# Top-32 attention: the kept softmax weights as a difference of two exponentials, and another order of the attention slots around the expert GELU

### What is the reference?

```python
# first experts, per sample: two chosen experts, exact GELU twice
h = gelu(einsum('bsd,edh->ebsh', x, w1) + b1)
eo = gelu(einsum('ebsh,eho->ebso', h, w2) + b2)
out = einsum('ebso,be->bso', eo, g)
# attention: 8 samples, 192 tokens, 8 heads of 16
S = einsum('bhqd,bhkd->bhqk', Q, K) / sqrt(16)
A = softmax(S, axis=-1)                    # over all 192 keys
vals, idx = top_k(A, 32)                   # only the 32 largest of a row are kept,
tkA = zeros_like(A).at[bi, hi, qi, idx].set(vals)   # not normalised again
values = einsum('bhqk,bhkd->bhqd', tkA, V)
return values @ W_o.T
```

### Which lines change?

The mask leaves the kernel. ScalarE computes a second set of exponentials, of `rest`, in which the 32 kept scores are a huge negative number, so that their exponential is zero. GpSimd subtracts it from the first set (what is left are the kept ones), and multiplies the difference by the inverse sum in a second operation, for all three tiles. VectorE keeps the inverse of the sums, now between rounds 0 and 1. On ScalarE, in the window behind a GELU block the exponentials come first, and the second exponentials of pair n-1 wait for VectorE's last round on it. The second sample's experts go to window 3 instead of 2, its projections move ahead of the scores of window 5, and the second expert's output goes to a PSUM bank of its own, so that its matmuls don't wait for the first one's GELU.

```diff
-                return 0 if f == 1 else NP * f - 6
+                return {1: 0, 2: 3}.get(f, NP * f - 6)
...
+            eo_ps = [ln_ps, hid_ps[0]]
...
-                        wait(pe, c_eo, 2 * b + k)
                         for j in range(NJ):
-                            last = pe.matmul(ln_ps[:, 0:T], ew[:, k, W1W + j * P:W1W + (j + 1) * P],
+                            last = pe.matmul(eo_ps[k][:, 0:T], ew[:, k, W1W + j * P:W1W + (j + 1) * P],
...
                     def queries(b):
+                        pe.wait_ge(c_eo, 2 * b + 2)
                         pe.wait_ge(p_xn, b + 1)
...
+                    def rest_exps(b, p):
+                        n = 4 * b + p
+                        for i in range(NT):
+                            act.wait_ge(d_top, OPS * n + 21 + i + 1)
+                            act.activation(exr[:, p, i, :], rest[:, p, i, :], ACT.Exp, scale=SCALE,
+                                           bias=nbias[:, p, i:i + 1]).then_inc(c_r, 1)
...
                     def window(n):                                   # ScalarE
+                        if batch_at(n, 1):
+                            exps(*divmod(n, NP))
+                        if n:
+                            rest_exps(*divmod(n - 1, NP))
                         if n >= 2:
                             copy_turned(*divmod(n - 2, NP))
                         qkv = batch_at(n, 2)
-                        if qkv == 1:
+                        if qkv in (1, 2):
                             exps(*divmod(n, NP))
                             copy_qk(qkv)
                         for m in scores_at(n):
                             copy_scores(*divmod(m, NP))
-                        if qkv != 1:
+                        if qkv not in (1, 2) and not batch_at(n, 1):
                             exps(*divmod(n, NP))
...
-                            if rnd == 2 and between:                 # VectorE
+                            if rnd == 1 and between:
                                 between()
...
-                    def mask(b, p, nd=ND):
+                    def inverse(b, p):
                         n = 4 * b + p
                         dve.wait_ge(c_e, 3 * n + 3)
                         dve.reciprocal(rz[:, p, :], zsum[:, p, :]).then_inc(d_rz, 1)
-                        for i in range(nd):
-                            dve.wait_ge(d_rz, n + 1)
-                            dve.wait_ge(d_top, OPS * n + 21 + i + 1)
-                            dve.tensor_scalar(keep[:, p, i, :], rest[:, p, i, :], NEG, rz[:, p, i:i + 1],
-                                              ALU.is_equal, ALU.mult).then_inc(d_keep, 1)
...
-                    def kept(b, p, parts=range(NT), nd=ND):          # GpSimd
+                    def kept(b, p):
-                        for i in parts:
-                            if i >= nd:
-                                wait_alone(pool, d_top, OPS * n + 21 + i + 1)
-                                wait_alone(pool, d_rz, n + 1)
-                                pool.tensor_scalar(keep[:, r, i, :], rest[:, r, i, :], NEG, rz[:, r, i:i + 1],
-                                                   ALU.is_equal, ALU.mult).then_inc(p_keep, 1)
+                        for i in range(NT):
                             if p < NP - 1:
                                 wait(pool, s_tpb, n - NP + 1)
-                            if i < nd:
-                                pool.wait_ge(d_keep, ND * n + i + 1)
-                            else:
-                                wait_alone(pool, p_keep, (NT - ND) * n + i - ND + 1)
-                            pool.tensor_tensor(prob[:, r, i, :], keep[:, r, i, :], ex[:, r, i, :], ALU.mult)\
+                            wait_alone(pool, c_r, 3 * n + i + 1)
+                            pool.tensor_tensor(prob[:, r, i, :], ex[:, r, i, :], exr[:, r, i, :], ALU.subtract)\
+                                .then_inc(p_diff, 1)
+                            wait(pool, d_rz, n + 1)
+                            wait_alone(pool, p_diff, 3 * n + i + 1)
+                            pool.tensor_tensor(prob[:, r, i, :], prob[:, r, i, :],
+                                               rz[:, r, i:i + 1].to_broadcast([P, T]), ALU.mult)\
                                 .then_inc(p_prob, 1)
```

More of the change, by code:

```diff
@@ L722, in build @@
             QR = T - P
-            p_keep = asem("p_keep")
-            ND = 2
             OPS = 24
@@ L747, in build @@
             rz = ab("rz", [P, NP, NT])
-            keep = ab("keep", [P, NP, NT, T])
+            exr = ab("exr", [P, NP, NT, T])
             prob = ab("prob", [P, NP, NT, T])
@@ L762, in build @@
                                   "ptcopy01", "ptcopy2", "ocopy", "product"))
-            (d_top, d_rz, d_keep) = (asem(n) for n in ("top", "rz", "keep"))
+            d_top, d_rz, c_r, p_diff = (asem(n) for n in ("top", "rz", "exprest", "difference"))
             (p_nb, p_prob, p_xn, p_h3, p_g, p_weo, p_h2) = (asem(n) for n in (
@@ L899, in turn @@
                         if experts:
-                            pe.wait_ge(c_eo, 2 * experts + 2)
+                            pe.wait_ge(c_eo, 2 * experts + 1)
                         if normed:
@@ L943, in window @@
                             pair_scores(*divmod(m, NP))
-                        if n >= 2 and qkv != 1:
+                        if n >= 2 and qkv not in (1, 2):
                             weigh(*divmod(n - 2, NP))
-                        if qkv and qkv > 1:
+                        if qkv and qkv > 2:
                             queries(qkv)
@@ L1009, in output @@
                         act.wait_ge(s_eo, 2 * b + k + 1)
-                        act.activation(eo[:, k, :], ln_ps[:, 0:T], ACT.Gelu,
+                        act.activation(eo[:, k, :], eo_ps[k][:, 0:T], ACT.Gelu,
                                        bias=ew[:, k, XW - 1:XW]).then_inc(c_eo, 1)
@@ L1131, in _ @@
                             act_copy_turned(act, 0, 8)
+                    rest_exps(B - 1, 3)
                     copy_turned(B - 1, 2)
@@ L1166, in mask @@
                         dve.reciprocal(rz[:, p, :], zsum[:, p, :]).then_inc(d_rz, 1)
-                        for i in range(nd):
-                            dve.wait_ge(d_rz, n + 1)
-                            dve.wait_ge(d_top, OPS * n + 21 + i + 1)
-                            dve.tensor_scalar(keep[:, p, i, :], rest[:, p, i, :], NEG, rz[:, p, i:i + 1],
-                                              ALU.is_equal, ALU.mult).then_inc(d_keep, 1)
                     def window(n):
-                        top(*divmod(n, NP), (lambda: mask(*divmod(n - 1, NP))) if n else None)
+                        top(*divmod(n, NP), (lambda: inverse(*divmod(n - 1, NP))) if n else None)
                     dve.wait_ge(s_cwr, 1)
@@ L1181, in _ @@
                         window(n)
-                    mask(B - 1, 3, NT)
+                    inverse(B - 1, 3)
                 @block.gpsimd
@@ L1188, in bias @@
                         for i in range(NT):
-                            wait(pool, c_e, 3 * (n - NP) + i + 1)
+                            wait(pool, c_r, 3 * (n - NP) + i + 1)
                             wait_alone(pool, d_top, OPS * n + i + 1)
@@ L1256, in _ @@
                         window(n)
-                    kept(B - 1, 3, nd=NT)
+                    kept(B - 1, 3)
                     residual(B - 1)
```

### What does the profiler show before the change?

The page is one execution under the profiler, slowest core; times in us unless marked ns, Lnnn a source line. Parts: engine busy times, 40 slices in busy tenths (PEclk is TensorE's granted clock), DMA queues, the critical chain, the costliest instruction groups (busy, mean ns, idle before and its releaser), DMA issues. The chain is left out here.

```text
span 750.0 us, 17466 instructions
## 1 busy us (share of the span) xinstructions
PE 512.4 (68%) x4711; PEld 403.8 (54%) x4712; DVE 467.3 (62%) x2391; ACT 375.8 (50%) x1620; POOL 181.0 (24%) x352
## 2 busy tenths in 40 slices
PE   4566666666666666666366787977878775650796
PEld 1255555555555555553345565656655653440696
DVE  3455555555555555555238689989899899932342
ACT  4345555555555455555336556566666663520363
POOL 3300000000000000000024435544545454426143
PEclk9655555555555555557586868677896895655799
DMA  4190000000000000000111101010101000002231
GB/s 148 55 330 4 0 0 0 0 0 0 0 0 0 0 0 0 0 0 0 56 58 57 58 1 58 0 58 2 58 15 46 0 2 0 2 1 77 75 91 43
DMA packets 14623, 24.30 MB, mean 32 GB/s; under 512 B 3392, under 2 KB 8640, under 8 KB 14448
## 3 DMA queue, kind: packets, MB, share of 16 engines
q1 hardware_dynamic: 13248, 20.96, 8.9%
q0 software_dynamic: 1184, 2.83, 1.1%
q10 hardware_dynamic: 144, 0.00, 0.0%
HBM read 18.45 MB, written 5.32 MB: 32 GB/s over the span
## 5 line engine op out<-in xcount | busy, mean ns | idle before, releaser
L492 PE MATMUL bank<-h,wh 128*128 128x8 f16 x2304 | 93.3, 171 | 92.6 <-DVE h L434 92.6
L492 PEld LDWEIGHTS bank<-h,wh 128*128 128x128 f16 x2304 | 76.8, 105 | 112.7 <-DVE h L434 112.6
L479 PE MATMUL bank<-xn_in,wi 128*128 (+1 forms) x392 | 120.3, 401 | 3.0 <-PEq L150 3.0
L448 ACT ACTIVATE sig_ig<-bank 128x16 f32<-128x16 f32 x192 | 35.3, 184 | 136.1 <-PE bank L492 136.1
L425 DVE SCALAR_TENSOR_TENSOR cell<-sig_ig 128x8 f32<-128x8 f32 x192 | 32.5, 169 | 112.8 <-ACT sig_ig L448 112.8
L479 PEld LDWEIGHTS bank<-xn_in,wi 128*128 128x128 f32 x392 | 98.6, 312 | 4.6 <-issue 4.5
L1159 DVE MATCH_REPLACE8 rest<-m,rest 128x192 f32<-128x192 f32 x288 | 95.6, 342 | 0.0
L1154 DVE MAX8 m<-rest 128x8 f32<-128x192 f32 x288 | 83.6, 345 | 0.0
L558 POOL MEMSET ones<- 8x128 f32 x1 | 0.2, 194 | 300.1 <-POOLq L368 300.1
L1209 POOL TENSOR_TENSOR prob<-keep,ex 128x192 f32<-128x192 f32 x96 | 55.3, 590 | 38.6 <-DVE keep L1171 33.9
L434 DVE TENSOR_TENSOR_SCAN h<-mul,add 128x40 f16<-128x40 f32 x192 | 46.5, 242 | 19.4 <-ACT add L463 0.4
(11 more groups left out here) (230 smaller groups left out, 1074.5 us busy)
## 6 DMA issues: line engine op xcount, KB each, us to landing
ew<-expert SPq DMA_DIRECT2D x16, 258.0 KB, 2.8
xw<-expert SPq DMA_DIRECT2D x1, 4112.0 KB, 13.9
ew<-expert SPq DMA_DIRECT2D x16, 256.5 KB, 3.3
scr_x<-blank SPq DMA_DIRECT2D x1, 2441.5 KB, 20.1
xs<-scr_x SPq DMA_DIRECT2D x19, 128.5 KB, 2.1
tw<-tokw SPq DMA_DIRECT2D x1, 512.0 KB, 3.9
x_sb<-xT SPq DMA_DIRECT2D x1, 512.0 KB, 4.7
h_in<-txtT SPq DMA_DIRECT2D x1, 512.0 KB, 6.5
```

The costliest lines, as they stand in the source:

```text
L479: pe.matmul(o, wi[:, j * P:(j + 1) * P], xn_in[:, cols], start=(j != 2), stop=False, skip_group_check=True)
L492: mm = pe.matmul(gate_out(j, k, q * B, (q + 1) * B), wh[w][:, j * P:(j + 1) * P], h16[:, :, part], start=False, stop=False, skip_group_che ...
```

### How long did it take before?

| | before |
|---|---|
| time, median of 3 | 755.09 us (751.33 to 757.0) |
| the profiled execution: its time, its span | 751.96 us, 750.0 us |
| VectorE (DVE), busy of the span | 467.3 us (62%) |
| ScalarE (ACT), busy of the span | 375.8 us (50%) |
| GpSimd (POOL), busy of the span | 181.0 us (24%) |
| TensorE (PE), busy of the span | 512.4 us (68%) |
| 540 to 600 us, DVE busy | 19.89, 19.93, 17.82 us of each 20 |
| 540 to 600 us, ACT busy | 13.68, 12.83, 11.88 us of each 20 |
| 540 to 600 us, POOL busy | 9.23, 12.42, 8.86 us of each 20 |

### Did it help?

The kernel now needs 1.8% more time.

The changed kernel takes 767.56 us (median of 4 runs, 761.73 to 771.25) where the kernel before took 753.44 us beside it: a ratio of 1.018, with a 95% interval of 1.013 to 1.023. It is about 14 us slower. The profiled execution took 768.22 us and has a span of 766.3 us, against 751.96 us and 750.0 us before.

A forecast was written before the change was run, and what follows sets the result against it. The prediction took VectorE to bound the kernel where the change acts, with all 32 windows one after the other. Its terms summed as 755 - 15 - 11 + 2 = 731 us, range 719 to 747.

The forecast's parts named there:

- a longer tail: After the last window: exponentials and six GpSimd operations take some 2 us more than masks and products did.
- First step: VectorE's windows: the two masks leave, 0.46 us in each of 32 windows, about 15 us saved.
- Second step: VectorE's wait for row sums behind seven GELU blocks: about 12 of 23 us remain, 11 saved.
- The sooner inverse: VectorE's inverse of the row sums, wanted one round (1.8 us) earlier, so some wait stays at each of seven blocks.
- Third step: Each window: ScalarE gets at most 1.1 us, GpSimd's six operations take 3.5 us; both fit into 7.25 us on average.
- The other side: Around seven GELU blocks ScalarE and GpSimd set the window: 5 us more wait each, 766 us; slower by over 1% 0.08.

### Why was the prediction wrong?

The prediction was 731 us, from 755 - 15 (the masks leave VectorE) - 11 (less waiting behind GELU) + 2 (a longer tail). The kernel came out at 767.56 us against 753.44 us beside it, 1.018 times (1.013 to 1.023).

In what follows a window is one pair of heads in the pipeline, 32 in all; a GELU block is the place in ScalarE's list where one sample's experts are done, in most of the stage every four windows; a period is the time from one GELU block to the next. VectorE's wait for the row sums is its wait for ScalarE's first exponentials, ahead of the inverse.

**The main cause.** The change moved work from VectorE, whose time around the GELU blocks was worth nothing, into ScalarE's list, whose length there counts, and put ScalarE's first exponentials where they cost some 10 us. From one GELU block to the next the time is set by ScalarE's in-order list together with its waits for TensorE, not by VectorE. The change lengthens that list by 12 second exponentials in four windows: ScalarE's work in a period goes from 21.0 to 25.0 us, the mean period from 33.0 to 36.3 us, and four periods make 12 of the 16.3 us between the two traces. Its idle time in a period is waiting for TensorE's next result (42.0 us in 138 us; for VectorE 1.4 us), which the added work hardly covered (11.3 us idle in a mean period, 12.1 before). With the difference of exponentials alone, without the reordering, the kernel took 760.02 us, 1.011 times (1.007 to 1.014) the kernel before. With the second exponentials cut to 8 of 192 columns the changed kernel took 759.55 us, about 8 us less, for 13.7 us less work on ScalarE. With the first exponentials put back behind the copies it took 757.98 us, about 10 us less. The two savings overlap: the whole loss is 14 us.

**First step, the one that failed: "VectorE bounds the kernel where the change acts", so each microsecond taken from a window shortens the stage, 15 us.** The windows did shorten where VectorE does not wait, from 7.71 to 7.11 us, by more than the 0.46 us that the step counted. But the kernel before with its two VectorE masks cut to 8 columns, 6 us less work for VectorE, took 751.8 us, 0.999 times (0.997 to 1.001) as long, and VectorE's wait for the row sums grew by 5.3 us. Only in the last eight windows, behind the last GELU block, did a saving show: with VectorE's masks cut short, eight windows took 56.7 us there instead of 58.2. Around the GELU blocks the 15 us were worth close to nothing. The step took two stretches in which VectorE was busy 19.9 of 20 us for the rule; but VectorE also waited 23.3 us, for ScalarE, in the same stage, and an engine that waits in most of the periods is only as fast as what it waits for. In a period of the kernel before, VectorE was busy 31.2 of 34.3 us and ScalarE 21.0: the busier one was not the one that paced.

The Trainium skill, "Perfetto Trace Analysis", section "Identifying the Most-Contended Engine", says that the engine with the highest occupancy is the most contended one and is to be optimized first. By that rule VectorE (62% of the span, ScalarE 50%) was the engine to relieve; here the kernel in which only VectorE's masks were cut short measured 0.999 times the time before, and the measurement decides.

**Second step: exponentials first behind a GELU block save 11 of the 23 us for which VectorE waited for the row sums.** The wait rose to 56.6 us, in 17 places. The kernel before with the new order alone, its masks kept, measured 752.45 us, 0.998 times (0.995 to 1.001). In the changed kernel the place of the exponentials even costs: with them put back behind the copies the kernel took 757.98 us, about 10 us less. The three exponentials had stood where ScalarE must wait for TensorE (the weighing of the values, then the matmul of the centring); moved ahead, they leave it idle there, 13.3 us in the stage against 1.3 before and 2.2 with them put back. TensorE's part changes too: behind the GELU blocks it waits up to 3.55 us for the turned weights, 0.79 us before, and its weighing and centring then take 2.2 to 2.4 us at all of the last six blocks, at a granted clock of 0.50 to 0.56, against 1.00 at most of them before. In the kernel before they took 1.37 us at five of those six, and with the exponentials put back 1.4 to 1.7 us at five. That microsecond is part of ScalarE's wait. The sooner inverse, which the prediction counted as a loss of 1.8 us at each block, cost nothing that shows: with the inverse one round later the changed kernel took 766.41 us, and its periods had the same two lengths to 0.01 us (37.26 and 34.40 us; 37.25 and 34.39 with the sooner inverse).

**Third step: ScalarE's and GpSimd's added work "still fit into 7.25 us on average".** The sizes were right: 1.13 us a window for three second exponentials (1.1 predicted), and GpSimd operations of 590 and 506 ns (590 predicted). The inference was not. ScalarE's busy time fits into four windows of 7.11 us, 28.4 us, but its busy time and its idle time, nearly all of it waits for TensorE, do not: 25.0 + 11.3 us make the mean period of 36.3 us. The tail after the last inverse grew by 1.0 us, where 2 were predicted.

**The other side.** The prediction named ScalarE and GpSimd, held by VectorE's last round and by a longer list, as the way to 766 us, and gave slower 0.08. That the time was right to 2 us is partly luck: it came from 5 us more at each of seven blocks, added to terms of which the largest, the 15 us, did not hold. Its mechanism was half right: ScalarE's list was the limit, but not because VectorE's last round holds it; from 487 to 625 us the second exponentials never waited for VectorE, and elsewhere in the stage four times, 9.3 us in all.

**What stays open.** The two parts measured alone, the new order (-0.4 us) and the difference of exponentials (+7.1 us), do not add up to +14 us: the order harms only beside the second exponentials. The wait before the centred copy is there with the order alone too (9.8 us), and why it costs nothing there is not shown.

TensorE's clock has a share that no run isolated. With the order alone the mean granted clock of an execution was 0.637, with the masks still there, against 0.653 in the kernel before; so a gain of the order may be hidden in its equal time. In the three periods compared above, the matmuls kept TensorE busy 26.5 us on average before and 28.1 us after. In the kernel before, a period with 4.2 us less matmul time was 4.1 us shorter; by that, some 1.5 of the 3.3 us by which the mean period grew go with the slower matmuls, an estimate. The clock alone does not explain the rest: the changed kernel's short period has 25.9 us of matmuls and is as long, 34.4 us, as the periods before with 27.9 us.

Nor was GpSimd's longer list changed by itself. The trace of the changed kernel gives it little: ScalarE's wait for turned weights was 3.2 of 138 us, and TensorE's centring waited for the sum of the experts at two blocks near the start of the stage, 4.9 us, against 4.5 us before.

### What carries over to other kernels?

To learn which engine paces a pipeline of in-order engines, cut it at an instruction that one engine repeats (here a table load) and compare the periods. In this case the pacing engine was the one whose waits were nearly all for the answers to its own requests; the busiest engine is only a candidate, above all when it waits anywhere in that period. The cheap test is to shorten one operation of the candidate alone and time the kernel. Moving work from it onto the one it waits for can make the kernel slower even where the second is idle a third of the time. Before an instruction is moved forward, ask which wait it covers where it stands, and which engine will wait longer for what now stands behind it.

### What did the runs show of the hardware?

Three second exponentials of 192 columns took 1.03 us from their start to the start of the next instruction (506.17 to 507.20 us in the changed kernel), three of 8 columns 0.57 us (502.44 to 503.01 us with them narrowed): 0.34 and 0.19 us each. A column costs 0.46 us / (3 x 184) = 0.83 ns, so 0.18 us of each, over half the price, is there whatever the width. The Trainium skill, "Perfetto Trace Analysis", section "Optimizing Scalar/DVE Operations", states an overhead per instruction of about 93 ns of engine time for ScalarE on SBUF; the part measured here is about twice that.

Periods with the same instructions come in two lengths that go with the clock granted to TensorE (means over a period between its two levels, 1.2 and 2.4 GHz). In the kernel before, 173 matmuls held TensorE 27.9 us at a granted clock of 0.75 and 23.7 us at 0.89, and the periods were 34.3 and 30.3 us; in the changed kernel 37.25 us at 0.73 and 34.39 us at 0.80. That fits with ScalarE waiting for TensorE, but no run changed the clock by itself. Nor does the length of TensorE's wait alone tell which clock follows: behind waits of 1.8 us the weighing and centring were slow at the last five blocks with the difference of exponentials alone (1.9 to 2.4 us), and behind 2.24 us they were fast at three of the last four with the exponentials put back (1.4 to 1.5 us).
